# A graph attention layer on one core: giving each K/V gather a bound for its indices

### What is the reference?

```python
Q_h = (x @ Wq + bq).reshape(N, H, D)
K_h = (x @ Wk + bk).reshape(N, H, D)
V_h = (x @ Wv + bv).reshape(N, H, D)
E = (edge_attr @ We + be).reshape(-1, H, D)
score = K_h[src_idx] * Q_h[dst_idx] / jnp.sqrt(D) * E
score = jnp.exp(jnp.clip(score.sum(-1, keepdims=True), -5.0, 5.0))
msg = V_h[src_idx] * score
wV = jax.ops.segment_sum(msg, dst_idx, num_segments=N)
Z = jax.ops.segment_sum(score, dst_idx, num_segments=N)
h_out = wV / (Z + 1e-06)
# the layer's output: layernorm(x + h_out)
```

### What does the change do?

Each gather of `kv_table` rows is given the bound 6399 (`NODES_PAD - 1`). An index greater than the bound is out of bounds: its row is left out, and with `oob_is_err=False` no error is raised for it. No index here is greater than the bound. The gathers of x rows (L367) stay as they were.

```diff
@@ -395,6 +395,7 @@
                         nc.gpsimd.indirect_dma_start(
                             out=kv[s][:, j, :], out_offset=None, in_=kv_table,
                             in_offset=bass.IndirectOffsetOnAxis(ap=idx[s][:, j:j + 1], axis=0),
+                            bounds_check=NODES_PAD - 1, oob_is_err=False,
                         ).then_inc(kv_ready[s], 16)
```

### What does the profiler show before the change?

The page is one execution under the profiler, slowest core; times in us unless marked ns, Lnnn a source line. Parts: engine busy times, 40 slices in busy tenths (PEclk is TensorE's granted clock), DMA queues, the critical chain, the costliest instruction groups (busy, mean ns, idle before and its releaser), DMA issues.

```text
span 2100.1 us, 40575 instructions
## 1 busy us (share of the span) xinstructions
PE 1807.6 (86%) x8306; PEld 1596.1 (76%) x8306; DVE 1242.1 (59%) x3444; ACT 292.0 (14%) x1331; POOL 1552.9 (74%) x1632
## 2 busy tenths in 40 slices
PE   6899988888888888888888888888888888888883
PEld 5799977777777777777777777777777777777772
DVE  6566655555555555555555555555555555555556
ACT  4211111111111111111111111111111111111104
POOL 6677777777777777777777777777777777777772
PEclk8555555555555555555555555555555555555555
DMA  6555544444544444444444444444444444444542
GB/s 226 172 144 139 142 134 132 132 134 131 134 130 134 131 134 131 135 131 134 132 134 132 133 132 133 132 133 132 131 134 131 134 131 135 131 134 130 135 130 86
DMA packets 207175, 284.26 MB, mean 135 GB/s; under 512 B 59301, under 2 KB 138890, under 8 KB 207146
## 3 DMA queue, kind: packets, MB, share of 16 engines
q0 software_dynamic: 76864, 157.00, 28.7%
q1 hardware_dynamic: 130282, 126.94, 20.7%
HBM read 272.70 MB, written 11.00 MB: 135 GB/s over the span
## 4 chain that ended last, share of the span: by engine, by line
POOL 59%; issue 21%; DMA 6%; DVE 6%; PE 5%; POOLq 1%; DVEq 1%; ACT 1%; SPq 0%; ACTq 0%
POOL kv L395 59%; DMA kv<-kv_table,idx 5%; PE banks L790 2%; PE banks L818 1%; DVE prod L541 1%; DVE msg L528 1%; PE banks L808 1%; DVE score L562 1%; DVEq L553 1%; DMA q_table<-q_parts 1%; PE banks L740 1%; DVE hot_bf L512 1%; POOLq L393 0%; POOLq L404 0%; ACT y L721 0%
## 5 line engine op out<-in xcount | busy, mean ns | idle before, releaser
L395 POOL DMA_INDIRECT kv<-kv_table,idx x1580 | 1504.3, 952 | 490.8 <-issue 404.6
L790 PE MATMUL banks<-w_all,edge 97*128 97x96 f32 x3224 | 804.4, 431 | 233.8 <-DVE prod L547 230.3
L790 PEld LDWEIGHTS banks<-w_all,edge 97*128 97x128 f32 x3224 | 719.7, 328 | 273.4 <-issue 247.3
L818 PEld LDWEIGHTS banks<-hot,msg 128*104 128x104 f32 x3224 | 657.8, 294 | 84.1 <-issue 74.8
L818 PE MATMUL banks<-hot,msg 128*104 128x32 f32 x3224 | 594.5, 349 | 6.8 <-DVE msg L528 6.8
L541 DVE TENSOR_TENSOR prod<-kv,banks 128x384 f32<-128x384 f32 x395 | 218.7, 554 | 573.4 <-DMA kv<-kv_table,idx 573.4
L808 PE MATMUL banks<-q_diag,hot_t 128*128 128x384 bf16 x1209 | 469.0, 526 | 0.9
L698 ACT ACTIVATE msg<-clipped 128x32 f32<-128x32 f32 x403 | 92.4, 229 | 1371.4 <-DVE clipped L569 1369.4
L547 DVE TENSOR_TENSOR prod<-prod,banks 128x384 f32<-128x384 f32 x403 | 223.1, 554 | 13.9
L562 DVE TENSOR_REDUCE score<-prod 128x32 f32<-128x384 f32 x403 | 219.9, 546 | 0.1
L808 PEld LDWEIGHTS banks<-q_diag,hot_t 128*128 128x128 bf16 x1209 | 161.2, 149 | 77.0 <-issue 73.5
(11 more groups left out here) (61 smaller groups left out, 237.6 us busy)
## 6 DMA issues: line engine op xcount, KB each, us to landing
edge<-in_edge_tiles SPq DMA_DIRECT2D x403, 192.0 KB, 2.6
q_diag<-q_table SPq DMA_DIRECT2D x1612, 18.0 KB
kv<-kv_table,idx POOLq DMA_INDIRECT x1580
kv_table<-kv_stage SPq DMA_DIRECT2D x10, 480.0 KB, 3.0
q_table<-q_parts SPq DMA_DIRECT2D x10, 360.0 KB, 3.6
x_buf<-in_x_tiles SPq DMA_DIRECT2D x10, 240.0 KB, 3.4
x_res<-in_x_rows SPq DMA_DIRECT2D x10, 210.0 KB
out_nodes<-y SPq DMA_DIRECT2D x10, 210.0 KB
```

The lines of the kernel that those rows point to most:

```text
L395: nc.gpsimd.indirect_dma_start(out=kv[s][:, j, :], out_offset=None, in_=kv_table, in_offset=bass.IndirectOffsetOnAxis(ap=idx[s][:, j:j + 1 ...
L790: last = nc.tensor.matmul(e_ps[b1][:, j * DIM:(j + 1) * DIM], edge[s1][:, j * TILE:(j + 1) * TILE], w_edge, start=True, stop=True)
L818: last = nc.tensor.matmul(sum_ps[b1], msg[b1][:, j, :], hot[slot(u, -1)][:, j, :], start=(j == 0), stop=(j == GROUP_TILES - 1))
```

### How fast was the old version?

| | |
|---|---|
| time, median of 3 | 2105.34 us (2103.51 to 2106.97) |
| profiled execution, its own time | 2102.13 us |
| its span | 2100.1 us |
| TensorE (PE) matmul busy | 1807.6 us, 86% |
| GpSimd (POOL) busy | 1552.9 us, 74% |
| VectorE (DVE) busy | 1242.1 us, 59% |
| ScalarE (ACT) busy | 292.0 us, 14% |
| DMA, mean rate | 135 GB/s |
| granted TensorE clock, mean | 0.512 |

### What happened to the run time?

The edit cost 4.3% of the run time.

The changed kernel takes 2195.49 us (2194.42 to 2196.22) against 2106.15 us before (2103.51 to 2106.99, four runs, one more than in the table above): 89.3 us more, ratio 1.0426, 95% interval 1.0413 to 1.044. The profiled execution took 2196.22 us, with a span of 2194.4 us (before: 2100.1).

A forecast was written before the change was run, and what follows sets the result against it. The prediction took GpSimd, starting one gather every 1.25 us, to bound the kernel. A comparison of 12 ns in each of 1580 gathers, 19 us, added to 2105 us gave 2124 us, 8 times in 10 between 2098 and 2250 us.

The forecast's parts named there:

- What bounds the kernel: Loop over groups: GpSimd sets the pace, starting a gather every 1.25 us, 0.95 us of work and 0.30 us between.
- a check of the bound inside the gather's own time: In each gather's 0.95 us on GpSimd: comparing 128 indices adds time on the path, 15.8 us per 10 ns.
- the size of the comparison: In each of 1580 gathers: 12 ns likeliest, 19 us in all; 10 to 20 ns if many indices are compared at once.
- a comparison index by index: In each gather: comparing every index by itself could take 100 ns, 158 us in all.
- The premise under that guess: In each gather on GpSimd: 946 ns over 128 indices, so 7.4 ns to handle one index.
- The register: Ahead of a gather in GpSimd's queue: setting a register for the bound would probably hide there.
- That nothing moves: In each gather: the bound is always compared and only its value differs; time within 0.2%, chance 0.37.
- The way to the other side: In each gather: no error to raise, a leaner path saves some 10 ns, giving 2089 us; chance of faster 0.08.
- the sum: Whole kernel: 2105 us plus 19 us for the comparison in the gathers, giving 2124 us.

### Why the prediction had the side and not the size

- **What bounds the kernel.** The prediction said that GpSimd sets the pace, with gathers back to back (each an indirect DMA that fetches 128 rows of K and V), one per 1.25 us, so that any time added to a gather is paid 1580 times. It also put a check of the bound inside the gather's own time. Both held. GpSimd's busy time grew by 94.0 us and the span by 94.3; the step went to 1.30 us, the idle time between gathers stayed at 0.30 us, and the time grew from 2106.15 to 2195.49 us.
- **Main cause.** An indirect DMA with a bound takes GpSimd longer, although no index is over the bound: the median gather went from 946 to 999 ns, and 53 ns x 1580 = 84 us of the 89.3 us measured (94.3 in the profiled pair). The same 76864 packets were moved.
- **The step that failed is the size of the comparison.** The prediction took 12 ns a gather as likeliest, 19 us in all, from a guess about comparing many indices at once, with 100 ns if each index were compared by itself. The term measured 53 ns. The likeliest value, 19 us more against the 89 measured, was too small by a factor of 4.7. The range reached 2250 us and held the time, but the only case given for its upper part was a comparison index by index, which is not what the runs show.
- **The premise under that guess was wrong too.** The prediction divided 946 ns by 128 indices and took 7.4 ns as the work on one. In kernels that left out part of the rows, gathers without a bound took 875 ns at 32 rows, 905 at 64 and 923 at 96, and with all 128 rows 946 to 959: (946 - 875) / 96 = 0.74 ns per row on top of some 850 ns for the instruction. The price of the bound is fixed too: 48 ns at 32 rows, 52 to 63 at 64, 49 at 96, 48 to 60 at 128 (53 by the change itself, 48 and 60 in loops with gathers of both kinds). So neither of the two estimates, both worked out from 7.4 ns an index, was of the right kind. The Trainium skill, "DMA: Bandwidth & Descriptors", section "Anatomy of one DMA — SWDGE (gpsimd) path", says of descriptor generation: "You can emit a lot of descriptors before the incremental cost shows up". These runs agree for their range: with four times the rows, 32 to 128, GpSimd worked 8% longer on a gather.
- **The register.** The prediction said that setting a register would hide in the engine's queue. It did: a move of 29 ns stands ahead of each gather, and with the register set once instead, and the bound kept, the kernel took 2197.8 us, ratio 1.0421 against 1.0426 with the moves.
- **That nothing moves** was the other case: the gather might always compare against a bound, so that only its value differs. It fell. With a bound the median gather is 53 ns longer, and the kernel takes 4.3% more time.
- **The way to the other side** was that a silent bound is leaner than the path that may raise an error. Half of that is so: with the bound in error mode the gather took 1012 ns and the kernel 2214.19 us, so silence saves 13 ns. But it saves that against a bounded gather in error mode, and not against the 946 ns of a gather with no bound.
- **What the sum left out** is the other 9 of the 93 us by which the gathers grew in all. With the gathers slower, 252 of them instead of 69 take longer than the usual one, 217 of them the fourth of a group of four, and the traces put these where VectorE's `msg` (the product of V and the scores) begins 0.2 to 0.4 us into the gather. That is a coincidence in time, seen alike in the traces of four kernels with a bound, and its cause is open. What inside the bounded gather takes the 53 ns is open too: no profile looks into the instruction.

### What carries over to other kernels?

Where GpSimd issues small indirect DMAs back to back, price an option of the instruction by the instruction and not by the row: here a bound cost about 50 ns on one of 946 ns, much the same from 32 to 128 rows, and 4.3% of the kernel. If every index is in range by construction, leave the bound out; if one is needed, the silent mode was 13 ns cheaper here than the error mode. Before guessing a cost per element, look for the same instruction at another size.

### What did the runs show of the hardware that was not expected?

- An indirect gather of 768-byte rows occupied GpSimd for 875 ns at 32 rows and 946 at 128. Nearly all is fixed.
- Taking the bound off half of the gathers won back only 22% of its cost: 69.7 us of extra time remained of 89.3. In a loop with gathers of both kinds, those without a bound had a median of 959 ns instead of 946 and those with it 1007 instead of 999, and the fourth gather of each group stayed long (1.038 us in the mean). Both kinds being slower when mixed was not explained.
- The fourth gather of a group was 75 ns longer in the mean where VectorE's `msg` began 0.30 to 0.39 us into it, and of the usual length where it began at 0.40 to 0.49 us (65 and 29 cases with the bound on all gathers). With the bound on half of them it was 89 ns (76 and 117 cases). What lengthens it was not isolated.
